# Moving the bias of a graph layer into TensorE's accumulation group, and four stores to another queue

## The diff under test

The bias is a ninth matmul in the accumulation group of alpha: a row of 128 ones against the one-row bias, 512 columns. GpSimd's eight bias adds and the wait for them are gone. The stores of experts 60 to 63 are issued by SyncE, after the loads of the layer's weights and ahead of the loads of `s1w` and `s2w`; GpSimd stores the other 60 experts as before and waits for both.

```diff
--- before.py
+++ after.py
@@ -110,6 +110,7 @@
         b0b = sb("b0b", [P, D])
         b1b = sb("b1b", [P, D])
         dwb = sb("dwb", [P, STEPS + 1])
+        one_row = sb("one_row", [1, P])
         rb = sb("rb", [P, E0])
         rw = sb("rw", [P, KD, E0])
         gw = sb("gw", [P, KD, E1])
@@ -242,10 +243,10 @@
         at_done, at_evac = sem("at_done"), [sem(f"at_evac{u}") for u in range(2)]
         dn_done, y_copied = sem("dn_done"), sem("y_copied")
         oa_ready, obb_ready = [[sem(f"{n}{u}") for u in range(OS)] for n in ("oa_ready", "obb_ready")]
-        o_stored = [sem(f"o_stored{u}") for u in range(OS)]
+        o_stored, o_last = [[sem(f"{n}{u}") for u in range(OS)] for n in ("o_stored", "o_last")]
         gat_ready = [sem(f"gat_ready{u}") for u in range(8)]
         gat_used = sem("gat_used")
-        be_hi, bias_added = sem("be_hi"), sem("bias_added")
+        be_hi = sem("be_hi")
         be_done, be_evac, al_done, al_evac, ga_done, ga_evac = [sem(n) for n in ("be_done", "be_evac", "al_done", "al_evac", "ga_done", "ga_evac")]
         lg1_done, sel1_ready, rank1_done, t1_ready, d1i_ready = [sem(n) for n in ("lg1_done", "sel1_ready", "rank1_done", "t1_ready", "d1i_ready")]
         s1_done, s1_act, s2_done, s2_evac = [sem(n) for n in ("s1_done", "s1_act", "s2_done", "s2_evac")]
@@ -385,9 +386,32 @@
                 sp.wait_ge(dn_done, e - 3)
                 expert_weights(e % 4, e)
 
+            def store_last(u, e, size):
+
+                def store(rows_, src):
+                    sp.dma_start(rows_, src).then_inc(o_last[u], 16)
+
+                def rows_of(n):
+                    sp.wait_ge(oa_ready[u], E0 // OS)
+                    if n == FEW:
+                        for h in range(2):
+                            store(slot_out[bass.ds(e * CAP, FEW), h * DH:(h + 1) * DH], ob[u][h * FEW:(h + 1) * FEW, 0:DH])
+                    elif n == P:
+                        for h in range(2):
+                            store(slot_out[bass.ds(e * CAP + h * FEW, FEW), :], ob[u][h * FEW:(h + 1) * FEW, 0:D])
+                    else:
+                        store(slot_out[bass.ds(e * CAP, P), :], ob[u][:, 0:D])
+                        sp.wait_ge(obb_ready[u], E0 // OS)
+                        store(slot_out[bass.ds(e * CAP + P, CB), :].rearrange("r (h c) -> h r c", h=2), ob[u][:, D:D + DH])
+
+                by_size(sp, size, rows_of)
+
             sp.wait_ge(sh_done, 2 * 4)
             sp.dma_start(wns, wn.rearrange("(k p) n -> p k n", p=P)).then_inc(ld_c, 16)
             sp.dma_start(wcs, wc.rearrange("(k p) n -> p k n", p=P)).then_inc(ld_c, 16)
+            word = size_word(sp, E0 // ER - 1)
+            for i in range(ER):
+                store_last(i % OS, E0 - ER + i, size_of(word, i))
             sp.wait_ge(dn_done, E0)
             sp.dma_start(s1w, sw1T.rearrange("(k p) n -> p k n", p=P)).then_inc(ld_s1, 16)
             sp.dma_start(s2w, sw2T.rearrange("(k p) n -> p k n", p=P)).then_inc(ld_s1, 16)
@@ -438,6 +462,7 @@
             pool.iota(ebase[:], pattern=[[CAP, E0]], base=0, channel_multiplier=0, allow_small_or_imprecise_dtypes=True)
             pool.iota(t1row[:, 3, :], pattern=[[1, 16]], base=0, channel_multiplier=0, allow_small_or_imprecise_dtypes=True)
             pool.memset(ones[:], 1.0)
+            pool.memset(one_row[:], 1.0)
             pool.memset(tri[:], 1.0)
             pool.memset(segs[:], 1.0)
             pool.memset(segs8[:], 1.0)
@@ -561,29 +586,20 @@
                 by_size(pool, size, rows_of)
 
             pool.wait_ge(sizes_ready, 1)
-            with pool.Fori(0, E0 // ER) as g:
+            with pool.Fori(0, E0 // ER - 1) as g:
                 word = size_word(pool, g)
                 for i in range(ER):
                     store_rows(i % OS, g * (ER // OS) + (i // OS + 1), g * ER + i, size_of(word, i))
 
             for u in range(OS):
-                pool.wait_ge(o_stored[u], 32 * (E0 // OS))
-            def add_bias(i):
-
-                pool.wait_ge(al_evac, i + 1)
-                pool.tensor_tensor(xres[:, i, :], xres[:, i, :], b1b[:], ALU.add).then_inc(bias_added, 1)
-
+                pool.wait_ge(o_stored[u], 32 * (E0 // OS - 1))
+                pool.wait_ge(o_last[u], 32)
             for j in range(NT * TOP):
                 i, k = j // TOP, j % TOP
-                if k == 3 and i >= 3:
-                    add_bias(i - 3)
                 if j >= 8:
                     pool.wait_ge(gat_used, j - 7)
                 pool.indirect_dma_start(gathered(j), None, slot_out, bass.IndirectOffsetOnAxis(gki[:, k, i:i + 1], 0),
                                         bounds_check=SLOTS - 1, oob_is_err=False).then_inc(gat_ready[j % 8], 16)
-
-            for i in range(NT - 3, NT):
-                add_bias(i)
 
 
             pool.wait_ge(d1i_ready, 1)
@@ -1114,7 +1130,6 @@
             add_alpha(NT - 1)
             for i in range(NT):
                 ve.wait_ge(ga_done, i + 1)
-                ve.wait_ge(bias_added, i + 1)
                 v.scalar_tensor_tensor(xres[:, i, :], ps[:, 6 + i % 2, :], cnt[:, i:i + 1], xres[:, i, :], ALU.mult, ALU.add).then_inc(ga_evac, 1)
                 ve.wait_ge(ga_evac, i + 1)
                 layernorm_tile(i)
@@ -1499,8 +1514,8 @@
                 if i >= 2:
                     pe.wait_ge(al_evac, i - 1)
                 for k in range(KD):
-                    last = mm(ps[:, 4 + i % 2, :], tokens(k, i), wcs[:, k, :], k == 0, k == KD - 1)
-                last.then_inc(al_done, 1)
+                    mm(ps[:, 4 + i % 2, :], tokens(k, i), wcs[:, k, :], k == 0, False)
+                mm(ps[:, 4 + i % 2, :], one_row[:], b1b[0:1, :], False, True).then_inc(al_done, 1)
             pe.wait_ge(be_evac, NT)
 
             def router1(i):
```

## The program it belongs to

```python
# layer 0, ffn: y = shared(x) + sum over a token's 6 experts of gate * expert_out
x = x + _L0_ffn_ref(_layernorm(x), ...)

def _L1_gnn_ref(x, wc, wn, bias, edge_index):
    alpha = x @ wc
    beta = x @ wn
    sums = segment_sum(beta[dst], src)
    gamma = sums / counts[:, None]
    return alpha + gamma + bias

x = x + _L1_gnn_ref(_layernorm(x), wc, wn, bias, edge_index)
```

## Where the time went without the edit

| | us |
|---|---|
| median of 3 runs | 1036.11 |
| lowest and highest | 1030.16, 1037.31 |
| time of the profiled execution | 1034.45 |
| its span in the profile | 1032.8 |

### Profiler output for the unedited kernel

The page is one execution under the profiler, slowest core; times in us unless marked ns, Lnnn a source line. Parts: engine busy times, 40 slices in busy tenths (PEclk is TensorE's granted clock), DMA queues, the critical chain, the costliest instruction groups (busy, mean ns, idle before and its releaser), DMA issues.

```text
span 1032.8 us, 15764 instructions
## 1 busy us (share of the span) xinstructions
PE 905.8 (88%) x4785; PEld 609.2 (59%) x4786; DVE 408.6 (40%) x738; ACT 141.8 (14%) x290; POOL 207.3 (20%) x272
## 2 busy tenths in 40 slices
PE   4998789998999898999999899899827889999991
PEld 2455677785444655777775675677513338738770
DVE  5995655577721122211122122112217875321112
ACT  2102500012100011111111111111111111111110
POOL 1000000000773011211112111111147850030003
PEclk9965589999999898999999999999977999999996
DMA  9999960204443279977789979997946530077965
GB/s 318 397 386 387 387 254 1 82 1 163 179 183 135 97 260 350 362 263 266 259 320 367 375 248 353 354 386 252 354 134 177 163 96 1 1 271 282 340 227 183
DMA packets 74323, 248.23 MB, mean 240 GB/s; under 512 B 13071, under 2 KB 13711, under 8 KB 64416
## 3 DMA queue, kind: packets, MB, share of 16 engines
q1 hardware_dynamic: 53584, 200.08, 53.5%
q0 software_dynamic: 18816, 44.05, 12.7%
q10 hardware_dynamic: 1872, 3.41, 0.9%
HBM read 164.94 MB, written 83.36 MB: 240 GB/s over the span
## 4 chain that ended last, share of the span: by engine, by line
PE 74%; DVE 9%; DMA 9%; issue 5%; ACT 1%; POOL 1%; DVEq 0%; SPq 0%; POOLq 0%; ACTq 0%
PE ps L1190 61%; PE ps L1248 5%; PE ps L1388 4%; DMA zone<-sorted_in 3%; DMA ring<-in_we 2%; DVE xres L1105 2%; PE ps L1201 2%; PE ps L1390 1%; PE ps L1295 1%; DVE heads_mem L840 1%; DMA zone<-in_we 1%; DMA xres<-in_x 1%; DMA zone<-slot_out,gki 1%; DVE stats L774 1%; DMA zone<-sorted_out,d1i 1%
## 5 line engine op out<-in xcount | busy, mean ns | idle before, releaser
L1190 PE MATMUL ps<-zone 128*128 128x128 f32 (+4 forms) x1198 | 218.7, 368 | 27.2 <-DVE zone L802 15.0
L1190 PEld LDWEIGHTS ps<-zone 128*128 128x128 f32 (+1 forms) x1198 | 146.1, 176 | 84.5 <-issue 71.0
L546 POOL DMA_DIRECT2D slot_out<-xnT x128 | 73.9, 578 | 365.9 <-ACT xnT L605 358.7
L1190 PE MATMUL ps<-ring,zone 128*64 128x256 f32 (+1 forms) x568 | 106.2, 436 | 6.4 <-issue 4.0
L1032 DVE TENSOR_TENSOR zone<-zone,ps 128x256 f32<-128x256 f32 (+1 forms) x49 | 23.0, 470 | 222.1 <-ACT zone L671 222.1
L1190 PE MATMUL ps<-zone,ring 128*128 128x128 f32 (+1 forms) x704 | 99.4, 300 | 3.4 <-DMA ring<-in_we 1.8
L539 POOL DMA_INDIRECT slot_in<-xn,dki x48 | 47.6, 992 | 266.7 <-issue 266.4
L1190 PEld LDWEIGHTS ps<-zone,ring 128*128 128x128 f32 x704 | 96.1, 193 | 7.3 <-issue 6.9
L1021 DVE COPY zone<-ps 128x512 f32<-128x512 f32 (+1 forms) x77 | 58.0, 753 | 89.1 <-PE ps L1388 50.4
L1190 PE MATMUL ps<-cur_hi,S 128*128 128x512 f32 x192 | 78.3, 408 | 9.9 <-issue 5.4
L605 ACT ACTIVATE xnT<-ps 128x512 f32<-128x512 f32 (+1 forms) x109 | 59.1, 543 | 183.4 <-PE ps L1190 123.8
(11 more groups left out here) (229 smaller groups left out, 886.8 us busy)
## 6 DMA issues: line engine op xcount, KB each, us to landing
ring<-in_we SPq DMA_DIRECT2D x39, 1536.0 KB, 9.2
zone<-in_we SPq DMA_DIRECT2D x32, 1536.0 KB, 9.8
slot_in<-zone SPq DMA_DIRECT2D x1, 24576.0 KB, 68.5
slot_out<-zone SPq DMA_DIRECT2D x1, 16384.0 KB, 110.8
zone<-slot_in SPq DMA_DIRECT2D x36, 256.0 KB, 7.9
spare<-in_we SPq DMA_DIRECT2D x6, 1536.0 KB, 9.1
slot_out<-xnT POOLq DMA_DIRECT2D x54, 128.0 KB, 7.3
zone<-slot_in SPq DMA_DIRECT2D x46, 128.0 KB, 7.8
```

Of the source, the lines that this page charges most:

```text
L546: pool.dma_start(rows_, src).then_inc(o_stored[u], 16)
L1190: return t_.matmul(o, l, r, start=start, stop=stop)
```

## Measured

The edit cost 0.66% of the run time.

| | before | after |
|---|---|---|
| median, us | 1032.71 | 1039.38 |
| lowest and highest of 20 runs, us | 1027.14, 1037.98 | 1031.3, 1043.97 |
| time of the profiled execution, us | 1034.45 | 1039.53 |
| its span in the profile, us | 1032.8 | 1037.9 |

The ratio of after to before is 1.0066, 95% interval 1.0049 to 1.0083: the change costs 6.8 us of 1032.7 (5.1 to 8.6). That is within 1%, but clear of the noise, and more than the 0 to 2 us of the prediction. The kernel before has a median of 1032.71 us over 20 executions, where the three of the table before had 1036.11.

A forecast was written before the change was run, and what follows sets the result against it. It took TensorE to be close to the limit of the tile stage and to end last after the change. Stores -2.5 us and TensorE +2.5 to +4.2 gave 0 to +2 us: 1036.5 us, range 1031.5 to 1040.

The forecast's parts named there:

- The stores: Between the last expert and the first gather: issuing the last stores from SyncE takes 2.5 us off 6.5 us.
- TensorE becomes the limit of the stage: In the tile stage: TensorE, already close to the limit, ends last once GpSimd's eight adds of 1.28 us are gone.
- The price of a bias matmul: On TensorE in each tile: full price, 1.2 us in the first and 0.89 in the other seven, 7.4 us.
- The idle time that absorbs some of it: TensorE's waits for VectorE in the tile stage, some 3.2 us in all, absorb part of the bias matmuls' 7.4 us.
- The clock: TensorE's tile at 837.30, 8.83 us at low clock: TensorE's part grows by 4.2 us, or 2.5 if it doesn't recur.
- the remote case: TensorE stays at the first tile's lower clock: seven tiles at 11.1 us, 22 us more, 1058 us; over 1% slower: 0.03.

## Looking back

### Why the prediction missed the size of the loss

The prediction was that the time would stay within 1%, at 1036.5 us and 0 to 2 us above the kernel before. It stayed within 1%, but the loss was 6.8 us (ratio 1.0066, 1.0049 to 1.0083). That the changed kernel's median of 1039.4 us lies in the stated range of 1031.5 to 1040 is in part luck: the forecast started from a median of 1036.1 over three runs, where twenty give 1032.7, so it began 3.4 us too high, and that made up for about half of the 6.4 us by which its loss of 0.4 us was too small. The main cause is the bias matmul on TensorE: with only the last four stores moved to SyncE the kernel was 2.8 us faster (ratio 0.9973, 0.9946 to 1.0000), with only the bias moved to TensorE it was 12.0 us slower (ratio 1.0116, 1.0079 to 1.0154). Point by point:

**The stores: right.** The prediction took 2.5 us off the 6.5 us between the last copy out of PSUM and the first gather. The trace shows 3.9 us instead of 6.5, and the run with the stores alone moved took 2.8 us less. The kernel in which only the bias was moved had 6.2 us there, the one with only the stores moved 3.9. The Trainium skill (DMA: Bandwidth & Descriptors, Specifications) gives SyncE's queues a first-byte latency of about 0.6 us against about 1 us for GpSimd's. The trace agrees in direction, and shows more: the last store landed in 2.40 us against 4.26.

**TensorE becomes the limit of the stage: right.** After the change no tile waits for VectorE, and every tile follows TensorE's own turn.

**The price of a bias matmul: mis-sized, 7.4 us for eight where they cost 10.0.** The prediction charged the rate of the neighbours, 7.13 / 8 = 0.89 us. A tile's turn, from its transposes to those of the next, is 8.26 us without bias and 9.46 with the one-row matmul, so each cost 1.20 us: 1.05 for itself and 0.15 in the matmuls and transposes around it. In the first tile it came to about 1.15 us and in the last, which the neighbour sum follows, to 1.60 (9.46 against 7.86). With the same bias over all 128 rows the turn was 9.12 us, 0.86 us for each. The Trainium skill (TensorE: Matmul & The Clock Gate, Why this matters for your kernels) says that a single matmul of 32 rows takes the time of one of 128. For one row these runs show a difference: 0.19 us more for the first, and the same 0.86 us for a second one right behind it.

**The idle time that absorbs some of it: right in size, but with a part left out.** The prediction had 3.2 us, and that is what the trace before shows in four waits. With no bias at all, neither on GpSimd nor on TensorE, the waits for VectorE shrank to 0.25 us and the stage to 69.1 us from 74.2: they had come from GpSimd's adds, beside which, ahead of two of the four waits, six adds of VectorE took 6.05 us instead of 5.03. Of the 5.1 us by which the stage shrank, 1.70 are its one slow tile, which didn't come. Each wait also cost about 0.22 us beyond itself, 0.16 in the turn that it ended and 0.06 in the transposes behind it, 0.9 us for the four, and that went with the waits.

**The clock: this is the step that failed.** Part of TensorE's time in the stage is spent at the lower clock of 1.2 GHz. The prediction took the one tile at the lower clock (8.83 us instead of 7.13) either to come again or to vanish, 0 or -1.7 us, and had TensorE staying at 1.2 GHz for the whole stage as the remote case. In the changed kernel three tiles had it, 3.4 us more than before, with TensorE busy from the start of these matmuls to their end; the same three were slow with the bias matmul alone. Moving the one-row matmul from beside the transposes to between beta and alpha took all three away (stage 78.4 us instead of 83.4), and so did spreading it over 128 rows (75.2 us). These stages come from one trace each, but the times of many executions bear them out: with the matmul moved the ratio to before was 1.0022 (0.9998 to 1.0046, 12 executions) against 1.0066 (1.0049 to 1.0083, 20 executions), 4.5 us less where the stage has 5.0. The clock averaged over whole executions fits but settles less. The time lost to it, (1 - granted clock) x span, is 3.6 us more after than before (77.8 against 74.2), but it doesn't say where: behind the stage alone the traces lost between 10.5 us (before) and 17.1 us (no bias), and 16.2 us in the changed kernel.

The sum with these sizes: 10.0 for the matmuls, -3.2 for the waits that they fill and -0.9 for what came with those waits, +3.4 for the two more slow tiles, -0.5 for a first tile of 9.35 instead of 9.88 us, makes 8.8 us, where the stage grew by 8.7. Less 2.6 for the stores that is 6.1 of the 6.8 us. So the loss was larger than the 0 to 2 us of the prediction for two reasons, the two more slow tiles with 3.4 us and the price of the matmuls with 2.6; the 0.9 and the 0.5 us take some of it back.

**What stays open.** The Trainium skill (TensorE: Matmul & The Clock Gate, Part 1) says that the clock follows how busy TensorE has recently been. The trace agrees where the first tile of the stage, after 18 us of idle time, begins at 1.2 GHz (granted clock 0.50 from 773 to 780 us). But the three later falls have only 0.69 us of idle time ahead of them, with four transposes and the one-row matmul. No single property explains them: one row over 308 instead of 512 columns, with a turn of 9.12 us, had none, 128 rows with the turn of 9.46 us, brought about by one more matmul of 204 columns, had none, and two one-row matmuls with a turn of 10.32 us had none, though they make the longest stretch of such work. Nor does the distance of the falls alone: they came at every second tile, 20.62 us apart, and two turns of the last of these kernels take 20.64 us. A meeting of light work at the end of a turn with a certain rhythm of the turns would fit, but that is a guess. The cause of the falls stays open, and each of these kernels was seen in one trace.

### What to carry to other kernels

Before work is moved from a side engine to TensorE, look at what would end last once it is there: freeing GpSimd was worth 5.1 us of the stage, and putting the bias on TensorE cost 14.3 (69.1 to 83.4 us). No kernel with the whole bias on TensorE was shown to be faster than the one in which only the stores were moved: the best had a ratio of 0.9987 against 0.9973. A matmul of one row costs at least a whole one; where the operand is there on all partitions, use all rows (in this kernel a matrix of 1/128 against the broadcast bias made the stage 8.2 us shorter), or try the one-row matmul between full ones, which made it 5.0 us shorter. And in a stage that repeats, read the granted clock tile by tile before taking a slow tile for an accident.

### What the runs showed of the hardware

- TensorE's clock fell to 1.2 GHz in the middle of a stage in which the engine never idled for more than 0.69 us at a time, at the same three tiles in both kernels that had the one-row matmul at the end of the group with turns of 9.46 us; each fall cost 1.70 us.
- The first one-row matmul behind full ones took 1.05 us, a second one behind it 0.86, and one over 128 rows 0.86, all with 512 columns of float32; with the one-row matmul in the turn the eight matmuls and four transposes of a tile together took 0.15 us longer.
- Twice the one-row work cost the stage only 1.9 us more (83.4 to 85.4), as the three slow tiles were gone with it.
- VectorE's add of two SBUF operands of 512 columns took 1.0 us longer when GpSimd added at the same time (six in 6.05 us against 5.03).
- From ScalarE's last copy to the first gather it was 6.2 and 6.5 us in the two kernels in which GpSimd issued the last stores, and 3.9 us in the changed kernel and in the one with the stores alone moved, where SyncE issued them.
